# Splitting seven product tiles into upper and lower parts through PSUM, in two halves

## The edit

The upper parts are copied by ScalarE a second time, half of the 1,008 columns at a time, into PSUM bank 1; VectorE subtracts that copy instead of the one in SBUF. One bank serves both halves in turn, so that the second copy waits for the first subtraction. `cut_upper` moves ahead of the first `take_picks` in VectorE's order; the second subtraction comes after `compare_targets`; ScalarE's second copy comes between the two halves of `compare_keys`. The parts lie one after the other in `xparts`, and the transposed sums move from bank 1 to bank 0, where the sums are.

```diff
-        xcut = cut_room[...][:, 0:CUT * (D + FD)].rearrange("p (a b) -> p a b", b=D + FD)
-        xparts = sb("xparts", [P, CUT, 2, D + FD], F32R)
+        CUTS = CUT * (D + FD)
+        CUT_HALF = CUTS // 2
+        xcut = cut_room[:].rearrange("p a b -> p (a b)")[:, 0:CUTS]
+        xparts = sb("xparts", [P, 2, CUT, D + FD], F32R)
...
-        p_zT, p_zxT = bank[1][:, 0:WIN], bank[1][0:D, WIN:2 * WIN]
+        Z_T = 2 * (D + FD)
+        p_zT, p_zxT = bank[0][:, Z_T:Z_T + WIN], bank[0][0:D, Z_T + WIN:Z_T + 2 * WIN]
+        p_cut = bank[1][:, 0:CUT_HALF]
...
-            def take_lower(layer, b, u):
+            def take_lower(layer, b, u, half):
                 k = layer * G + b * SLOTS + u
-                dve.wait_ge(s_cut, k + 1)
+                here = slice(half * CUT_HALF, (half + 1) * CUT_HALF)
+                dve.wait_ge(s_half, 2 * k + half + 1)
                 dve.wait_ge(s_seg, k + CREDIT)
-                nc.vector.tensor_tensor(xparts[:, :, 1, :], xp[k % PAIR][:, 0:CUT, :], xcut,
-                                        ALU.subtract).then_inc(s_lower, 1)
+                nc.vector.tensor_tensor(lower[:, here], whole[:, here], p_cut, ALU.subtract).then_inc(s_lower, 1)
...
                             copy_features(layer, b, u + 1)
+                        cut_upper(layer, b, u)
+                        if another:
                             take_picks(layer, b, u + 1, 0)
-                        cut_upper(layer, b, u)
-                        take_lower(layer, b, u)
+                        take_lower(layer, b, u, 0)
                         if another:
                             compare_targets(layer, b, u + 1)
+                        take_lower(layer, b, u, 1)
+                        if another:
                             take_picks(layer, b, u + 1, 1)
...
+            def copy_half(k, half):
+                if k + half:
+                    act.wait_ge(s_lower, 2 * k + half)
+                nc.scalar.activation(p_cut, xcut[:, half * CUT_HALF:(half + 1) * CUT_HALF],
+                                     ACT.Copy).then_inc(s_half, 1)
...
                         copy_upper(k)
+                        copy_half(k, 0)
                         if not (last and u >= SLOTS - 2):
                             compare_keys(layer, b, u + 2, 0)
+                        copy_half(k, 1)
+                        if not (last and u >= SLOTS - 2):
                             compare_keys(layer, b, u + 2, 1)
...
-                        pe.wait_ge(s_lower, k + 1)
+                        pe.wait_ge(s_lower, 2 * k + 2)
+                        if k:
+                            pe.wait_ge(s_zT, k)
```

More of the change, by code:

```diff
@@ L92, in gnn_kernel @@
         cut_room = sb("cut_room", [P, ROOM, SUB * NODE_P])
-        xcut = cut_room[:].rearrange("p a b -> p (a b)")[:, 0:CUT * (D + FD)].rearrange("p (a b) -> p a b", b=D + FD)
-        xparts = sb("xparts", [P, CUT, 2, D + FD], F32R)
+        CUTS = CUT * (D + FD)
+        CUT_HALF = CUTS // 2
+        assert CUTS % 2 == 0 and CUT_HALF <= 512
+        xcut = cut_room[:].rearrange("p a b -> p (a b)")[:, 0:CUTS]
+        xparts = sb("xparts", [P, 2, CUT, D + FD], F32R)
         xg = [sb(f"xg{u}", [P, TILES, D]) for u in range(SLOTS)]
@@ L193, in gnn_kernel @@
         p_parts = bank[0][0:WIN, 0:2 * (D + FD)]
-        p_zT, p_zxT = bank[1][:, 0:WIN], bank[1][0:D, WIN:2 * WIN]
+        Z_T = 2 * (D + FD)
+        assert Z_T + 2 * WIN <= 512
+        p_zT, p_zxT = bank[0][:, Z_T:Z_T + WIN], bank[0][0:D, Z_T + WIN:Z_T + 2 * WIN]
+        p_cut = bank[1][:, 0:CUT_HALF]
         p_sel = [bank[3 + i][:, 0:SELW] for i in range(BANKS)]
@@ L253, in gnn_kernel @@
         s_upper = sem("upper_parts_set")
+        s_half = sem("upper_half_in_psum")
         s_lower = sem("lower_parts_set")
@@ L654, in cut_upper @@
                 dve.wait_ge(s_prod, k + (1 + CREDIT))
-                nc.vector.tensor_scalar(xcut.bitcast(I32), xp[k % PAIR][:, 0:CUT, :].bitcast(I32), -(1 << 12), None,
+                whole = xp[k % PAIR][:, 0:CUT, :].rearrange("p a b -> p (a b)")
+                nc.vector.tensor_scalar(xcut.bitcast(I32), whole.bitcast(I32), -(1 << 12), None,
                                         ALU.bitwise_and).then_inc(s_cut, 1)
-            def take_lower(layer, b, u):
+            def take_lower(layer, b, u, half):
                 k = layer * G + b * SLOTS + u
-                dve.wait_ge(s_cut, k + 1)
+                here = slice(half * CUT_HALF, (half + 1) * CUT_HALF)
+                whole = xp[k % PAIR][:, 0:CUT, :].rearrange("p a b -> p (a b)")
+                lower = xparts[:, 1, :, :].rearrange("p a b -> p (a b)")
+                dve.wait_ge(s_half, 2 * k + half + 1)
                 dve.wait_ge(s_seg, k + CREDIT)
-                nc.vector.tensor_tensor(xparts[:, :, 1, :], xp[k % PAIR][:, 0:CUT, :], xcut,
-                                        ALU.subtract).then_inc(s_lower, 1)
+                nc.vector.tensor_tensor(lower[:, here], whole[:, here], p_cut, ALU.subtract).then_inc(s_lower, 1)
             def join(k):
@@ L842, in copy_upper @@
                 act.wait_ge(s_cut, k + 1)
-                nc.scalar.activation(xparts[:, :, 0, :], xcut, ACT.Copy).then_inc(s_upper, 1)
+                nc.scalar.activation(xparts[:, 0, :, :].rearrange("p a b -> p (a b)"), xcut,
+                                     ACT.Copy).then_inc(s_upper, 1)
+            def copy_half(k, half):
[3 more added lines that the diff above has]
+                                     ACT.Copy).then_inc(s_half, 1)
             def copy_transposed(s_trans, count, s_copied, place=0):
@@ L988, in sum_tiles @@
                         last = nc.tensor.matmul(p_parts, onehots[:, j, :],
-                                                xparts[:, j, :, :].rearrange("p a b -> p (a b)"), **ends)
+                                                xparts[:, :, j, :], **ends)
                     else:
```

## The program it belongs to

```python
W = (edge_attr @ ew + eb).reshape(edge_attr.shape[0], x.shape[1], rw.shape[1])
xj = x[src]
msg = jnp.einsum('ei,eio->eo', xj, W)
agg = jax.ops.segment_sum(msg, dst, num_segments=x.shape[0])
return agg + x @ rw + rb
```

## Baseline

| | before |
|---|---|
| median of 3 executions | 11596.12 us (11569.31 to 11602.56) |
| profiled execution | 11565.69 us, span 11563.8 us |
| granted TensorE clock, mean | 0.827 of full speed |
| TensorE busy | 8842.1 us (76%), 44926 matmuls |
| VectorE / ScalarE / GpSimd busy | 60% / 44% / 51% |
| chain that ended last | PE 71%, issue 24%, DVE 1%, ACT 2% |
| ScalarE `xparts<-cut_room` L843, x375 | 1049 ns each |
| ScalarE `distance` L879 and `low_hot` L883 | 761 and 760 ns each, four of both per half |
| VectorE `cut_room<-xp` L655 / `xparts<-xp,cut_room` L663 | 694 / 1208 ns each |
| VectorE one-hot of targets `hot` L579 | 3068 ns each |
| VectorE `spread<-mask,bank` L631, 400 elements from a bank | 568 ns each |

### Profiler output for the unedited kernel

The page is one execution under the profiler, slowest core; times in us unless marked ns, Lnnn a source line. Parts: engine busy times, 40 slices in busy tenths (PEclk is TensorE's granted clock), DMA queues, the critical chain, the costliest instruction groups (busy, mean ns, idle before and its releaser), DMA issues.

```text
span 11563.8 us, 122061 instructions
## 1 busy us (share of the span) xinstructions
PE 8842.1 (76%) x44926; PEld 8057.2 (70%) x44926; DVE 6984.3 (60%) x7407; ACT 5042.7 (44%) x8079; POOL 5860.9 (51%) x6010
## 2 busy tenths in 40 slices
PE   4777777777777677777777777777777777777787
PEld 3777777777777577777777777756777776777777
DVE  4666666666666565666666666555666666566665
ACT  3444444444444444444444444444444444444444
POOL 3555555555555355555555555534555554555552
PEclk7888888888888688888888888878888888888887
DMA  3111111111111111111111111110111111111010
GB/s 29 19 18 19 19 19 19 18 19 19 19 19 18 17 19 19 18 19 19 19 19 19 19 18 19 19 18 17 19 19 18 19 19 19 18 19 19 18 20 16
DMA packets 497075, 219.23 MB, mean 19 GB/s; under 512 B 303728, under 2 KB 447728, under 8 KB 496478
## 3 DMA queue, kind: packets, MB, share of 16 engines
q1 hardware_dynamic: 255300, 159.40, 5.6%
q0 software_dynamic: 192000, 49.54, 5.1%
q10 hardware_dynamic: 49178, 2.46, 0.5%
HBM read 207.43 MB, written 3.49 MB: 18 GB/s over the span
## 4 chain that ended last, share of the span: by engine, by line
PE 71%; issue 24%; another core or an unknown queue 2%; ACT 2%; DVE 1%; ACTq 0%; DVEq 0%
PE bank L1035 41%; PE bank L991 22%; PE bank L988 4%; PE bank L978 1%; PE bank L1007 1%; PE bank L1008 1%; ACT distance L879 0%; PE bank L1093 0%; ACT low_hot L883 0%; PE bank L1002 0%; PE bank L1105 0%; ACT xparts L843 0%; PE bank L1001 0%; DVE spread L631 0%
## 5 line engine op out<-in xcount | busy, mean ns | idle before, releaser
L439 POOL DMA_INDIRECT xg<-node_table,idx x6000 | 5860.1, 977 | 5561.5 <-DMA ea<-in_edge_attr 2957.9
L1035 PE MATMUL bank<-nodes,low_hot 128*128 128x400 f32 x27000 | 5489.3, 361 | 536.5 <-issue 443.4
L1035 PEld LDWEIGHTS bank<-nodes,low_hot 128*128 128x128 f32 x27000 | 5200.0, 200 | 715.0 <-issue 646.4
L991 PE MATMUL bank<-xp,hot 128*112 128x144 f32 x13500 | 2633.7, 342 | 1751.2 <-issue 1737.8
L631 DVE TENSOR_TENSOR spread<-mask,bank 128x400 f32<-128x400 uint8 x3375 | 1833.6, 568 | 3330.3 <-remote 1680.5
L991 PEld LDWEIGHTS bank<-xp,hot 128*112 128x112 f32 x13500 | 2267.7, 218 | 2078.7 <-issue 2075.4
L879 ACT ACTIVATE distance<-key,low_id 128x640 bf16<-128x640 int16 (+1 forms) x3000 | 2073.7, 761 | 1401.7 <-remote 1320.6
L883 ACT ACTIVATE low_hot<-distance,one 128x640 fp32r<-128x640 bf16 (+1 forms) x3000 | 2068.0, 760 | 0.0
L636 DVE TENSOR_REDUCE xg<-spread 128x80 f32<-128x2000 f32 x750 | 1521.0, 2028 | 25.6
L586 DVE TENSOR_TENSOR xp<-xg,bank 128x3200 f32<-128x3200 f32 x375 | 1304.9, 3480 | 15.2 <-issue 13.4
L843 ACT ACTIVATE xparts<-cut_room 128x1008 fp32r<-128x1008 f32 x375 | 393.3, 1049 | 1879.5 <-issue 1177.9
(11 more groups left out here) (104 smaller groups left out, 1479.1 us busy)
## 6 DMA issues: line engine op xcount, KB each, us to landing
key<-edge_keys SPq DMA_DIRECT2D x375, 288.0 KB
xg<-node_table,idx POOLq DMA_INDIRECT x6000
ea<-in_edge_attr SPq DMA_DIRECT2D x375, 64.0 KB
ea<-in_edge_attr SPq DMA_DIRECT2D x375, 36.0 KB
idx<-in_src SPq DMA_DIRECT2D x375, 8.0 KB
node_table<-rows SPq DMA_DIRECT2D x3, 781.2 KB
xp<-node_table SPq DMA_DIRECT2D x9, 192.0 KB
xp<-in_x SPq DMA_DIRECT2D x2, 781.2 KB
```

Source lines behind the costliest of these rows:

```text
L439: pool.indirect_dma_start(out=xg[u][:, j, :], out_offset=None, in_=table[:, :], in_offset=bass.IndirectOffsetOnAxis(ap=idx[u][:, j:j + 1], ...
L991: nc.tensor.matmul(p_z, onehots[:, j, :].bitcast(F32), products[:, j, :], **ends)
L1035: last = nc.tensor.matmul(p_sel[t % BANKS], low_hot[:, f, t, :], nodes[i][:, f, :, :].rearrange("p d f -> p (d f)"), start=(f, i) == (0, 1 ...
```

## Measured

New time over old: 1.0338, so slower.

| | before | after |
|---|---|---|
| median | 11589.4 us (11569.31 to 11633.67, 8 runs) | 11987.55 us (11957.28 to 12004.26, 8 runs) |
| ratio | 1 | 1.0338 (95%: 1.032 to 1.0355) |
| profiled execution | 11565.69 us, span 11563.8 us | 11946.05 us, span 11944.3 us |
| TensorE busy | 8842.1 us | 8933.1 us |
| granted clock, mean | 0.827 | 0.838 |

The account below looks back on a forecast made before the run. TensorE, held down by a throttle, was taken to bound the kernel. A sum 2.3 us later in 250 groups gave 575 us idle, of which 60 to 100 us stayed lost: 11,670 us, between 11,380 and 12,000.

Parts of the forecast that it names:

- the term that was to make the kernel slower: On TensorE before the sums: new idle time of 575 us, of which 60 to 100 us was counted as lost.
- terms put at nothing: Added work of about 1.2 us on ScalarE and 0.15 us on VectorE, given no share of the forecast time.
- The gap before the sums: On TensorE: the sum begins 2.3 us later at full clock, behind ScalarE's second half copy; 575 us in all.
- two thirds of the groups: Share of 375 groups taken as exposed to the later sum: 250 x 2.3 = 575 us.
- The repayment: On TensorE: idle time lowers mean activity, starved stretches shrink; a tenth to a fifth stays lost, 60 to 100 us.
- 0.15 us: Work the change adds to VectorE, which was held to be off the path.
- 1.2 us: Work added to ScalarE: two half copies of about 0.6, from 1.05 for the whole.
- 1 us less in each of 375 groups: Rival on TensorE: gaps put off or break up throttling, giving about 11,250 us; any faster outcome had chance 0.27.
- throttle on mean activity: On TensorE: a throttle holds mean activity down; a group takes about 28.8 us, some 19 us work at full clock.

Follow-up runs that it names:

- both halves early: The changed kernel with ScalarE's second half copy right behind its first and VectorE's second subtraction ahead of the comparison of targets: 11848.16 us, ratio 1.0329.

## Looking back

### Why the prediction was wrong

The forecast was 11,670 us, some 0.6% slower than before; measured were 11,987.55 us against 11,589.4, 3.4% slower. The range up to 12,000 held; the size was a fifth of what came. The direction held by luck: the term that was to make the kernel slower cost nothing that can be measured, and terms put at nothing made it slower.

**Main cause.** The largest single part of the slowdown that the runs isolate is the route of the upper parts: VectorE takes them from PSUM, where ScalarE has copied them, and no longer from SBUF. With both halves in their early places, the route through PSUM gave a ratio of 1.0329 and the subtraction from SBUF 1.0123: 2.0%, about 230 us. ScalarE's two copies, made but not read, gave 1.0124 into PSUM and 1.013 into SBUF, so no cost shows of their 1.16 us a group or of their writes (the intervals are 0.6% wide to each side). What is left is VectorE's source and the hand-over between the two engines. The lengths of their waits don't explain it: a kernel in which VectorE waited 7.2 us in all for the copies was as slow (1.0307) as one with 253.7 us (1.0329), and ScalarE's waits for VectorE were 516 us and 480 us in those two and 11.6 us in the changed kernel (1.0338). A read from PSUM without any hand-over was not tried, so that the source alone is argued and not shown. The time appears as longer starved stretches of TensorE (the part of each group in which it gets few matmuls through, with nothing named that it waits for): its idle time before the 144-column sums was 2302.7 us with the route through PSUM and 1897.5 us without.

**The rest, about as large.** Multiplied out, and taking the parts as independent, the change is: the early cut 0.9936; layout, split subtraction and bank 0 together 1.0188 (1.0123 / 0.9936), with bank 0 alone 0.9986; the route through PSUM 1.0203; the second half late 1.0009. By quotients of the medians the second and third are 1.020 and 1.018, so that neither is clearly the larger. The layout and the split were not told apart.

**The gap before the sums: there in the records, but not time lost.** The prediction found that ScalarE's second copy, behind eight key operations, would hold up the sum by 2.3 us in a group at full clock, 575 us in all. The trace shows TensorE without a record for 2.08 us there, and 648 us more idle time before those products. Two things were wrong in it all the same. VectorE's own order, which it took to end earlier, makes most of the gap: with ScalarE's second copy moved ahead of the key operations, 699.9 us of the 853.0 remained. And the gap was taken for idle time of TensorE. In the changed kernel the records of the picks end at 5041.92 and the sum's first is at 5044.00, but VectorE's take of the last pick begins at 5050.66, after waiting 5.46 us, and ScalarE's next key comparison at 5050.71, after 7.67 us. Both wait for the semaphore that TensorE raises with that pick. So TensorE's last pick was still outstanding throughout the gap. By the recorded updates of this semaphore that holds at the start of the sum in 312 of the 369 groups that have one, and 650 of the 737 us of idle time before the sums' first products lie ahead of it. The prediction read one group of the kernel before, in which the picks had really ended (the update came at 5043.29, with the last record); in 270 of 367 groups of that kernel it comes over 2 us after the sum has begun, so that far fewer than two thirds of the groups were open to a later sum.

**The repayment: nearly nothing lost, but for another reason.** The prediction let 80 to 90% of the gap come back, because idle time would lower a throttle's mean, and took the remaining 60 to 100 us as the whole cost of the change. Closing the gap in the changed kernel moved the ratio from 1.0338 to 1.0329, within the noise; opening one in the kernel before, by moving its one subtraction behind the comparison of targets, gave 0.992 (there too 650 of 735 us lie ahead of the last pick's semaphore). The idle time only changed its row: before the picks and both kinds of sum together it was 2,797 us in the changed kernel and 2,795 us with the gap closed. No repayment by a throttle is needed for that, and none is shown: the gap lay mostly in a wait that was there anyway. A wait that stands behind the last pick's semaphore is another matter: with the second copy behind all the key operations it was 6.8 us a group, 2,548 us in all, and the kernel took 14,527.45 us, 2,679 us more than with both halves early.

**The step that failed: that the rest was priced by its own durations.** The prediction gave VectorE's subtraction in halves "0.15 us", ScalarE 1.2 us, and dropped both since neither engine was on the path; the layout it did not price at all, and the early cut (0.6% gained) neither. For ScalarE's work no cost showed. For VectorE's part the durations were right too (675 ns a half from PSUM, 677 ns from SBUF) and yet the route through PSUM cost 2.0%, and the layout or the split another 1.9%. These terms, put at nothing, are the whole result. What makes them lengthen TensorE's starved stretch no duration and no named wait shows; that stays open.

Three figures of the prediction are slightly off without bearing on this: a tenth to a fifth of 575 us is 58 to 115 us, 1 us less in each of 375 groups gives 11,221 us and not 11,250, and a group takes 29.3 us and not 28.8.

**What accompanies it.** The mean of GpSimd's 6,000 gather instructions is lower in most of the slower kernels. The table has all kernels; the three marked with a star ran on another chip:

| kernel | ratio | GpSimd gather, mean ns | idle before 288-column / 144-column / picks, us |
|---|---|---|---|
| subtraction late, in SBUF | 0.992 | 986 | 833 / 1166 / 429 |
| early cut alone | 0.9936 | 978 | 289 / 1497 / 494 |
| bank 0 alone * | 0.9986 | 975 | 173 / 1495 / 701 |
| before | 1 | 977 | 205 / 1751 / 537 |
| halves early, from SBUF | 1.0123 | 961 | 316 / 1898 / 315 |
| halves early, from SBUF, unread copies into PSUM * | 1.0124 | 964 | 350 / 1739 / 326 |
| halves early, from SBUF, unread copies into SBUF * | 1.013 | 961 | 414 / 1709 / 304 |
| second copy early, from PSUM | 1.0307 | 950 | 700 / 1966 / 165 |
| halves early, from PSUM | 1.0329 | 947 | 288 / 2303 / 205 |
| the change | 1.0338 | 949 | 853 / 1725 / 219 |
| second copy last, from PSUM | 1.2663 | 951 | 6010 / 0 / 129 |

In the kernel before, a gather instruction that meets VectorE's subtraction takes 1.64 us in place of 0.95 (the timeline of that kernel, start and length first):

```profile
6010.29 1.21 DVE L663 TENSOR_TENSOR xparts<-xp,cut_room 128x1008 fp32r<-128x1008 f32 x1
6010.68 1.64 POOL L439 DMA_INDIRECT xg<-node_table,idx  x1 [0.30 <-issue]
...
6012.62 0.95 POOL L439 DMA_INDIRECT xg<-node_table,idx  x1 [0.30 <-issue]
```

The Trainium skill, page "SBUF — State Buffer", section "SBUF: two separate sides", says that VectorE and GpSimd share one port pair as an exclusive lock, which a VectorE operation with two SBUF inputs can also hold against a GpSimd operation that reads SBUF, and that the loser blocks for the whole instruction. The trace agrees: 1.64 us beside such an instruction. With both halves early the mean was 961 ns with both inputs in SBUF and 947 ns with one in PSUM, 14 of the 28 ns by which the change lowers it. So the change does relieve GpSimd, by 163 us in all (5860.1 to 5697.0), and none of it reaches the end: GpSimd's wait for a transfer (by the pages, that of the edge features `ea`) grew from 2957.9 to 3561.3 us. Whether the undisturbed gathers also lengthen TensorE's starved stretch, or the two merely go together, is open. The kernel with the second copy last has the mean of the changed one (951 ns) at 1.2663, so the time can rise without it; no kernel changed the gathers alone.

### What to carry to other kernels

A gap in an engine's records isn't idle time as long as its earlier work is outstanding. Look for who waits for that work, and when the wait ends: ahead of that moment a new wait cost nothing measurable here, behind it it counted in full. Before blaming the wait that the trace shows most clearly, open the same wait in the old kernel and close it in the new one. The route of an operand through another memory may cost 2% though its instruction is no longer, and a new layout or split as much; neither can be read off the durations. GpSimd, relieved here, waited for a transfer anyway and gained only a longer wait for it.

### What the runs showed of the hardware

The starved stretches themselves are the surprise. From the windows of the kernel before, all engines (stretch, length, busy of PE, PEld, DVE, ACT, POOL, then clock, DMA share, GB/s):

```profile
5010.00:5015.00 5.00, 5.00 (x34) 4.99 (x33) 4.96 (x5) 4.27 (x6) 3.84 (x4) 1.00 0.06 7
5015.00:5020.00 5.00, 1.40 (x8) 0.92 (x7) 0.95 (x3) 2.53 (x4) 3.78 (x5) 1.00 0.07 7
5020.00:5025.00 5.00, 1.89 (x5) 1.00 (x5) 0.51 (x1) 0.00 (x0) 2.17 (x3) 0.51 0.05 5
5025.00:5030.00 5.00, 4.88 (x19) 4.55 (x20) 4.10 (x4) 4.33 (x8) 0.00 (x0) 0.50 0.00 2
5030.00:5035.00 5.00, 5.00 (x28) 5.00 (x27) 4.10 (x6) 1.40 (x4) 0.00 (x0) 0.96 0.35 81
```

TensorE first does little at a granted clock of 1.00 (2.4 GHz), and only then does the clock fall to 0.50 (1.2 GHz). The fall follows the idleness; it doesn't begin it. The Trainium skill, page "TensorE: Matmul & The Clock Gate", section "What's actually happening", describes a gate that halves the array's clock after idleness and releases it after activity. The trace agrees as to the clock at 5020 and its return by 5035; the idleness of 5015 to 5020 comes ahead of the gate. The stretch isn't only one of missing matmul records: VectorE, which needs the last pick of the group, waits for it.

```profile
5019.94 0.57 DVE L631 TENSOR_TENSOR spread<-mask,bank 128x400 f32<-128x400 uint8 x1 [4.05 <-remote]
...
5025.62 0.57 DVE L631 TENSOR_TENSOR spread<-mask,bank 128x400 f32<-128x400 uint8 x1 [5.11 <-remote]
```

The semaphores of these two picks come 5.7 us apart, where at full clock forty 400-column products take 7.53 us in the same trace, and so the eight of a pick 1.5 us. That is later than the halved clock alone would make them. But it isn't an even slowness of the products. In the kernel with the subtraction late, VectorE waits and then takes three picks at once:

```profile
6030.37 0.57 DVE L631 TENSOR_TENSOR spread<-mask,bank 128x400 f32<-128x400 uint8 x1 [1.68 <-remote]
...
6033.89 1.53 DVE L631 TENSOR_TENSOR spread<-mask,bank 128x400 f32<-128x400 uint8 x3 [2.95 <-remote]
```

The recorded updates of their semaphores lie 0.09 us apart, far less than the 1.5 us of a pick. Elsewhere an update comes within 0.02 us of the end of the pick's last record: in the changed kernel at 5034.45, 5037.56 and 5059.89 us for records that end at 5034.44, 5037.55 and 5059.88. In the starved stretch it came 8.7 us behind in the changed kernel (5050.63 for 5041.92) and 10.9 us behind in the kernel with the second copy last (6042.76 for 6031.86). Whether products or only their completion is held up no row names, and these runs don't settle it. I called it a throttle on mean activity; no run needs that reading, and the 2% for the route through PSUM is not explained by it.
